# Gated cross-attention and top-2 expert layer on one Trainium2 core: block list in two parts, first 24 expert blocks woven into the end of the attention pipeline

## The chip, the cores and the metric

The kernel runs on one core of one Trainium2 chip. The metric is device time in microseconds (us) for one execution; three runs of the kernel before took 668.56, 669.35 and 670.05 us, median 669.35 us. All data is float32.

## The reference

`x` and `ctx_1024` are (128, 64, 128): 8192 tokens of 128 numbers. Cut to what matters:

```python
x = x + tanh(g_xattn[0]) * xattn(layernorm(x), ctx_1024, ctx_1024, ...)   # 16 heads of 8, rope, softmax over 64 keys
x = x + tanh(g_ffn[0]) * ffn(layernorm(x), ...)

def ffn(x):                                    # 8 experts, top 2, hidden 256
    logits = xt @ gate_w.T + gate_b
    top_v, top_i = top_k(logits, 2)
    h0 = einsum('td,ehd->eth', xt, w0) + b0
    h1 = einsum('td,ehd->eth', xt, w1) + b1
    out_all = einsum('eth,edh->etd', h0 * silu(h1), w2) + b2
    w = softmax(top_v)
    return (w * out_all at top_i).sum over the two
```

Each token goes to two of eight experts, so 16384 (token, expert) rows pass through the expert layer. With the reference's inputs the experts 0 to 7 get 1401, 1266, 4381, 1471, 3562, 2468, 1370 and 465 of them; of the first 52 tiles of tokens (6656 tokens) they get 1158, 1012, 3521, 1145, 2983, 1999, 1155 and 339.

## The kernel before

**Attention pipeline.** The tokens are 64 tiles of 128 (T = 64). `steps` (L77) runs one software pipeline over them, written for every engine: in step k of lap ii each stage works on the tile 8 ii + k - lag, with a lag for each stage (SCORE 6, PROB 7, BACK 8, WO 9, XN2 11, GATE 12, TOP 13, ROUTE 16, PLACE 17, SCATTER 18). The last lap (ii = 7) runs k from 2 to 25, and from k = 14 on the early stages have no tile left: these last twelve steps only drain. Below, "step k" is always a step of this last lap. Each engine executes its part of a step in the order written; engines meet only at semaphores.

**Routing.** Per step, ScalarE (ACT) normalizes a tile into `routed` (L729, stage XN2), TensorE (PE) computes its gate logits (L621), VectorE (DVE) finds the top two, and every fourth step (ROUTE and PLACE, tiles in groups of 4) PE and DVE turn the picks into row numbers in `rows_by_expert`, a DRAM table with a region for each expert; `base` (L1037) holds the next free row of each. GpSimd (POOL) then sends the tile's rows there in step k of SCATTER with two indirect DMAs (L812), one for each of the two experts. `routed` is a ring of 8 tiles, so XN2 waits until the scatter of the tile 8 earlier has landed. POOL also computes, every second step, `rstd` and `shift` of the norms (L828 to L835) and in PLACE steps the softmax weights (L859 to L866).

**Block list.** After the last attention step DVE makes the list of 136 blocks of 128 rows, all of one expert (L1077 to L1117); each block's entry holds its first row, its expert, and a bit that says whether the expert differs from that of the block 8 earlier. SyncE (SP) scatters eight pads (L442), waits for all of the scatters and loads, block by block, the 128 rows (`rows`, L457, 65 KB) and, where the bit is set, the expert's weights (`wall`, L460, 450 KB); both are rings of 8 slots.

**Expert blocks.** `block_steps` (L89) runs another pipeline: PE turns the rows of block n (L644), multiplies by w2 for block n - 3 (L653) and by w1, w0 for block n - 1 (L667); ACT copies the turned rows (L752), applies silu (L760) and weights the result (L766); DVE copies the destinations (L1127), multiplies (L1137) and adds b2 (L1146); POOL sends the 128 results to `results_by_slot` with one indirect DMA (L885). DVE's L1127 of block j waits until the results of block j - 8 have landed. SP loads `rows` of block j when DVE has copied the destinations of block j - 8, and `wall` of block j when DVE has finished the result of block j - 8.

**Last part.** Per group of 4 tiles SP loads both results, DVE adds them, POOL adds them to x and SP stores (L476 to L481, L1159, L900).

## Time and profile before

| | us |
|---|---|
| median of 3 runs | 669.35 (668.56 to 670.05) |
| the profiled execution, its own time | 670.23 |
| its span | 668.4 |
| PE busy | 546.5 (82%) |
| DVE busy | 492.6 (74%) |
| POOL busy | 449.9 (67%) |
| ACT busy | 441.7 (66%) |
| moved by DMA | 86.11 MB, mean 129 GB/s |

Busy time is summed for each engine over the span; engines overlap. The views used further down are the page's table of 40 slices, windows (busy time of each engine in a stretch), the timeline (instructions in order of start: start us, busy us, engine, line, operation), and the groups by line.

### The profile page before, as it was taken

To read this page: it belongs to the slowest core of one execution; us is meant where nothing else is said; L and a number is where in the kernel's file an instruction comes from. 1 tells how busy PE (TensorE), PEld (TensorE's weight loads), DVE (VectorE), ACT (ScalarE), POOL (GpSimd) and SP (SyncE) were. 2 spreads that over 40 slices of the span, in tenths; PEclk is the share of its full clock that TensorE was granted. 3 is DMA by queue.
4 is the path that set the end of the run, shared out by engine and by line. 5 is a ranking of instruction groups with operands and counts; after the bars stand their busy time and mean duration, and the time that the engine had idled before them with its cause. 6 is when DMAs were issued, how large, how long until landed. Compare 5 with 4: busy or idle time off the path is not lost.

```text
span 668.4 us, 23340 instructions
## 1 busy us (share of the span) xinstructions
PE 546.5 (82%) x6379; PEld 448.3 (67%) x6379; DVE 492.6 (74%) x1863; ACT 441.7 (66%) x1215; POOL 449.9 (67%) x643
## 2 busy tenths in 40 slices
PE   1789999999999999999999301999999999999300
PEld 0456777677677777777766201988999999999300
DVE  6478999999999999999998360555666566656332
ACT  1477888888888888888888200666777677776200
POOL 5542457887888888788887764456666666657465
PEclk9899999999999999999999555899999999999755
DMA  3221212323213232121111023897348837589399
GB/s 100 66 66 51 70 51 64 90 64 84 71 61 86 64 86 66 57 75 55 47 41 41 32 64 99 273 318 255 91 116 292 292 93 223 175 289 306 134 326 316
DMA packets 81050, 86.11 MB, mean 129 GB/s; under 512 B 15932, under 2 KB 65503, under 8 KB 81008
## 3 DMA queue, kind: packets, MB, share of 16 engines
q1 hardware_dynamic: 72304, 68.59, 33.9%
q0 software_dynamic: 8448, 16.93, 7.2%
q8 instruction: 21, 0.34, 0.2%
q14 instruction: 21, 0.17, 0.1%
q10 hardware_dynamic: 256, 0.07, 0.1%
HBM read 92.80 MB, written 25.91 MB: 178 GB/s over the span
## 4 chain that ended last, share of the span: by engine, by line
PE 47%; issue 11%; POOL 10%; DMA 10%; DVE 10%; SPq 7%; ACT 3%; ACTq 1%; DVEq 1%; POOLq 0%
PE ps L667 14%; PE ps L653 7%; PE ps L535 5%; PE ps L595 5%; POOL rows_by_expert L812 4%; PE ps L521 4%; DMA k_bd<-results_by_slot 3%; PE ps L579 3%; DMA rows<-rows_by_expert 3%; DMA rows_by_expert<-routed,place_i 2%; SPq L406 2%; DVE peak L982 2%; PE ps L644 2%; PE ps L568 2%; POOL rstd L832 1%
## 5 line engine op out<-in xcount | busy, mean ns | idle before, releaser
L885 POOL DMA_INDIRECT results_by_slot<-yw,home_i x136 | 133.7, 983 | 84.2 <-DVE home_i L1127 66.9
L812 POOL DMA_INDIRECT rows_by_expert<-routed,place_i x128 | 126.9, 992 | 36.9 <-issue 33.2
L667 PE MATMUL ps<-rows_t,wall 128*128 128x128 f32 x1088 | 145.5, 277 | 0.0
L667 PEld LDWEIGHTS ps<-rows_t,wall 128*128 128x128 f32 x1088 | 134.3, 194 | 0.0
L1137 DVE SCALAR_TENSOR_TENSOR act_t<-ps,wall,silu 128x128 f32<-128x128 f32 x272 | 82.9, 346 | 69.6 <-ACT silu L760 65.2
L760 ACT ACTIVATE silu<-ps,wall 128x128 f32<-128x128 f32 x272 | 85.2, 364 | 55.0 <-PE ps L667 54.9
L535 PEld LDWEIGHTS ps<-ident,probs 128*128 128x128 f32 x512 | 54.6, 141 | 56.3 <-issue 37.5
L698 ACT COPY probs_t<-ps 128x512 f32<-128x512 f32 x128 | 68.9, 589 | 30.6 <-PE ps L535 30.5
L653 PE MATMUL ps<-wall,act_t 128*128 128x128 f32 x544 | 84.1, 277 | 1.4 <-DVE act_t L1137 1.4
L982 DVE TENSOR_REDUCE peak<-ps 128x16 f32<-128x1024 f32 x64 | 77.6, 1213 | 5.4 <-PE ps L521 5.2
L989 DVE TENSOR_TENSOR probs<-ps,peak 128x1024 f32<-128x1024 f32 x64 | 78.4, 1224 | 0.2
L521 PE MATMUL ps<-k_bd,q_rot 64*64 64x512 f32 x512 | 70.6, 621 | 9.2 <-DMA k_bd<-k_rot 4.5
L595 PE MATMUL ps<-turned,kq_by_dim 128*128 128x256 f32 x256 | 73.1, 409 | 2.1 <-ACT turned L702 1.4
L736 ACT ACTIVATE probs<-probs 128x512 f32<-128x512 f32 x128 | 72.9, 617 | 0.7 <-DVE probs L989 0.4
L653 PEld LDWEIGHTS ps<-wall,act_t 128*128 128x128 f32 x544 | 71.9, 192 | 2.1 <-DVE act_t L1137 1.8
L535 PE MATMUL ps<-ident,probs 128*128 128x128 f32 x512 | 70.3, 280 | 3.6 <-ACT probs L736 3.4
L644 PE MATMUL ps<-ident,rows 128*128 128x128 f32 x136 | 38.6, 284 | 30.5 <-DMA rows<-rows_by_expert 30.3
L752 ACT COPY rows_t<-ps 128x128 f32<-128x128 f32 x136 | 35.8, 263 | 31.9 <-PE ps L644 31.8
L766 ACT ACTIVATE yw<-y_sb,weight 128x128 f32<-128x128 f32 x136 | 54.3, 399 | 2.0 <-DVE y_sb L1146 2.0
L702 ACT COPY turned<-ps 128x512 f32<-128x512 f32 x75 | 45.1, 601 | 13.4 <-PE ps L549 9.7
L595 PEld LDWEIGHTS ps<-turned,kq_by_dim 128*128 128x128 f32 x256 | 44.0, 191 | 12.2 <-issue 1.4
L961 DVE TENSOR_TENSOR rope_mul<-ps,by_dim 128x512 f32<-128x512 f32 x64 | 44.1, 689 | 10.4 <-PE ps L595 8.3
(135 smaller groups left out, 1056.9 us busy)
## 6 DMA issues: line engine op xcount, KB each, us to landing
wall<-weights_by_expert SPq DMA_DIRECT2D x136, 450.0 KB
rows<-rows_by_expert SPq DMA_DIRECT2D x136, 65.0 KB
k_bd<-results_by_slot SPq DMA_DIRECT2D x16, 512.0 KB, 5.0
x_sb<-in_x SPq DMA_DIRECT2D x64, 64.0 KB, 2.3
ctx_in<-in_ctx SPq DMA_DIRECT2D x64, 64.0 KB
k_bd<-k_rot SPq DMA_DIRECT2D x256, 16.0 KB
out<-x_sb SPq DMA_DIRECT2D x16, 256.0 KB, 4.4
results_by_slot<-yw,home_i POOLq DMA_INDIRECT x136
```

Source lines behind the costliest of these rows:

```text
L521: last = nc.tensor.matmul(score_ps[64 * b:64 * b + 64, u, :], q_rot[rows_u, n, 2 * h + b, :], k_bd[rows_u, n, :, P * h + 64 * b:P * h + 64 ...
L535: last = nc.tensor.transpose(pt_ps[:, u, j * P:(j + 1) * P], probs[:, r, u, 2 * j:2 * j + 2, :].rearrange("p h k -> p (h k)"), ident[:])
L595: last = nc.tensor.matmul(proj_ps[:, 256 * turn:256 * turn + 256], w[:, turn, :], turned[:, r:r + 2, src, :], start=True, stop=True)
L653: last = nc.tensor.matmul(ps[:, 6 + r, 0:D], act_t[:, r, c, :], wall[:, q, 2 * H + c * D:2 * H + (c + 1) * D], start=(c == 0), stop=(c == 1))
L667: last = nc.tensor.matmul(ps[:, 2 * r + w, c * P:(c + 1) * P], wall[:, q, w * H + c * P:w * H + (c + 1) * P], rows_t[:, r, :], start=True, ...
L736: nc.scalar.activation(v, v, ACT.Exp, scale=SCALE).then_inc(exp_done, 1)
L760: nc.scalar.activation(silu[:, r, c, :], ps[:, 2 * r + 1, c * P:(c + 1) * P], ACT.Silu, bias=wall[:, (k - HIDDEN) % 8, WALL - 2 + c:WALL - ...
L812: nc.gpsimd.indirect_dma_start(out=rows_dram, out_offset=bass.IndirectOffsetOnAxis(ap=place_i[:, r, slot:slot + 1], axis=0), in_=routed[:, ...
L885: nc.gpsimd.indirect_dma_start(out=result_dram, out_offset=bass.IndirectOffsetOnAxis(ap=home_i[:, r, :], axis=0), in_=yw[:, r, :], in_offs ...
L982: nc.vector.tensor_reduce(peak[:, r], v, AX.X, ALU.max).then_inc(peak_done, 1)
L989: nc.vector.tensor_tensor(probs[:, r], v, peak[:, r].unsqueeze(3).to_broadcast([P, 2, 8, S]), ALU.subtract).then_inc(shifted, 1)
L1137: last = nc.vector.scalar_tensor_tensor(act_t[:, r, c, :], ps[:, 2 * r, c * P:(c + 1) * P], wall[:, (k - GLU) % 8, WALL - 4 + c:WALL - 3 + c],
```

## The change

Three things are changed. First, the block list is made in two parts. After `base` of tile 51 is known (in PLACE of step k = 9) DVE makes a list of 96 blocks from the full blocks that the first 52 tiles fill: 9, 7, 27, 8, 23, 15, 9 and 2 of them for the experts 0 to 7, of which the first 96 are taken. The other 40 blocks (35 of them live) are listed after the last attention step. The list now lies along the partitions (one block per partition, so DVE's operations are narrow) and SP brings it to one partition by way of DRAM, with two DMAs for each part. Second, the first 24 blocks' steps are written into the attention steps k = 14 to 25, two for each, on PE, ACT, DVE and POOL; they use one PSUM bank for the turned rows (4) and one for results (5). Third, SP loads the first eight walls and rows, then two more laps, before the pads; the pads wait for `pad_ready`, which DVE gives after step 25 and all the woven block steps.

With the counts above, the number of `wall` loads follows from the list: 64 before (19 of them for blocks 0 to 23); with the change 54 in the first 96 blocks (23 of them for blocks 0 to 23) and 39 in the last 40, 93 in all.

```diff
+EARLY_TILES = 52
+EARLY = 96
+WOVEN = 3
-def steps(engine, step):
+def steps(engine, step, block_step):
...
     for k in range(FIRST, LAP + SCATTER):
         step(T // LAP - 1, k)
+        if k >= LAP + SCATTER - 12:
+            for n in range(2 * (k - LAP - SCATTER + 12), 2 * (k - LAP - SCATTER + 13)):
+                block_step(n // 8, n % 8)
 def block_steps(engine, lap):
-    lap(0, 8)
-    with engine.Fori(1, BLOCKS // 8) as ii:
+    with engine.Fori(WOVEN, BLOCKS // 8) as ii:
         lap(ii, 8)
     lap(BLOCKS // 8, BLOCK_DRAIN)
+def rows_bank(ii, k):
+    return 4 if woven(ii) else 4 + k % 2
+def result_bank(ii, r):
+    return 5 if woven(ii) else 6 + r
...
+            def fetch_words(part, first, count):
+                sp.wait_ge(list_ready, part + 1)
+                sp.dma_start(words_dram[first:first + count, :], blk_word[0:count, part:part + 1]).then_inc(words_in, 16)
+                sp.wait_ge(words_in, 32 * part + 16)
+                sp.dma_start(blk_words[:, first:first + count],
+                             words_dram[first:first + count, :].rearrange("b a -> a b")).then_inc(words_in, 16)
+                sp.wait_ge(words_in, 32 * part + 32)
...
+            fetch_words(0, 0, EARLY)
+            sp.wait_ge(w_in2, 48 * E + 16)
...
+            for k in range(8):
+                sp.dma_start(wall[:, k, :], wall_dram[bass.ds(first[k] // 2 % 8 * P, P), :]).then_inc(wall_in[k], 16)
+            for q in range(8):
+                sp.wait_ge(scat[q], 32 * ((EARLY_TILES - 1 - q) // 8 + 1))
+            for k in range(8):
+                sp.dma_start(rows[:, k, :], rows_dram[bass.ds(first[k] // 16, P), :]).then_inc(r_in[k], 16)
+            for lap in range(1, WOVEN):
+                load_blocks(lap, True)
+            sp.wait_ge(pad_ready, 1)
...
+            with sp.Fori(WOVEN, EARLY // 8) as lap:
+                load_blocks(lap, True)
+            fetch_words(1, EARLY, BLOCKS - EARLY)
+            for q in scat:
+                sp.wait_ge(q, 32 * T // 8)
+            sp.wait_ge(pads, 16 * (E + 1))
+            with sp.Fori(EARLY // 8, BLOCKS // 8) as lap:
+                load_blocks(lap, True)
...
                 if block_runs(ii, k, ROWS_T):
-                    if block_runs(ii, k, ROWS_T + 2):
-                        pe.wait_ge(rt_ready, j - 1)
-                    nc.tensor.transpose(ps[:, 4 + k % 2, 0:P], rows[:, k, 0:D], ident[:]).then_inc(rt_done, 1)
+                    if block_runs(ii, k, ROWS_T + 1):
+                        pe.wait_ge(rt_ready, j)
+                    else:
+                        pe.wait_ge(mixed_ready, T)
+                        pe.wait_ge(v_ready, T)
+                    nc.tensor.transpose(ps[:, rows_bank(ii, k), 0:P], rows[:, k, 0:D], ident[:]).then_inc(rt_done, 1)
...
-                    if block_runs(ii, k, RESULT + 2):
+                    if block_runs(ii, k, RESULT + 1) and woven(ii):
+                        pe.wait_ge(yb_done, j)
+                    elif block_runs(ii, k, RESULT + 2):
                         pe.wait_ge(yb_done, j - 1)
...
+                    if isinstance(ii, int) and 4 * g + 4 == EARLY_TILES:
+                        dve.wait_ge(base_s, g + 1)
+                        list_words(count_blocks(0, marks_full, full), full, full, None, 0)
...
+            steps(dve, step, block_step)
             dve.wait_ge(base_s, T // 4)
             nc.vector.tensor_copy(pad_i[:], base[:]).then_inc(pad_ready, 1)
+            n = count_blocks(lst_early, marks, blocks_of)
...
+            list_words(n + 6, left, weight_e, taken[:, 0:1], 1)
```

`count_blocks` is the three operations of L1077 to L1083 of before; `list_words` is 20 further ones, all on 16 numbers a partition or fewer.

Three places show what moves. The first is POOL in steps k = 15 to 19: before, the rows of a tile are sent in pairs (`rows_by_expert`), with the norms in step 16 and the weights in step 17 between them, and eight in a row follow.

```order
260 L812 DMA rows_by_expert<-routed,place_i 66688x130 x4
261 L828 TENSOR_TENSOR neg_mean<-mv,minus_one 128x4
264 L835 TENSOR_TENSOR shift<-neg_mean,rstd 128x4
265 L812 DMA rows_by_expert<-routed,place_i 66688x130 x2
266 L859 TENSOR_TENSOR odds<-odds,one 128x4
269 L866 TENSOR_TENSOR routed<-routed,odds 128x4
270 L812 DMA rows_by_expert<-routed,place_i 66688x130 x8
```

In the changed kernel the same stretch of POOL has the results of woven blocks (`results_by_slot`) behind each pair.

```order
261 L874 DMA rows_by_expert<-routed,place_i 66688x130 x2
262 L946 DMA results_by_slot<-yw,home_i 16384x128
263 L874 DMA rows_by_expert<-routed,place_i 66688x130 x2
264 L890 TENSOR_TENSOR neg_mean<-mv,minus_one 128x4
267 L897 TENSOR_TENSOR shift<-neg_mean,rstd 128x4
268 L946 DMA results_by_slot<-yw,home_i 16384x128 x2
269 L874 DMA rows_by_expert<-routed,place_i 66688x130 x2
270 L921 TENSOR_TENSOR odds<-odds,one 128x4
273 L928 TENSOR_TENSOR routed<-routed,odds 128x4
274 L946 DMA results_by_slot<-yw,home_i 16384x128 x2
275 L874 DMA rows_by_expert<-routed,place_i 66688x130 x2
276 L946 DMA results_by_slot<-yw,home_i 16384x128 x2
```

In all, 21 result scatters (blocks 0 to 20) now stand between the last 24 row scatters. The second place is ACT in step k = 16 of the changed kernel: the exponential of the routing weights (`odds`) stands between silus, and a table load on each side of it; before, the kernel has one table load in this part, ahead of the first silu.

```order
311 L825 ACTIVATE yw<-y_sb,weight 128x128
312 L762 COPY turned<-ps 128x512
313 L789 ACTIVATE routed<-x_sb,shift,rstd 128x2x128
314 L801 ACT_TABLE_LOAD
315 L801 ACTIVATE odds<-gap 128x4
316 L811 COPY rows_t<-ps 128x128
317 L819 ACT_TABLE_LOAD
318 L819 ACTIVATE silu<-ps,wall 128x128 x2
```

Step 20 has the same pair, so there are five loads where there was one. The third place is SP of the changed kernel, where the rows and walls of block 24 and later stand behind the pads (the last four of eight are shown).

```order
215 L396 TENSOR_LOAD pad_i
218 L508 DMA rows_by_expert<-pad_rows 128x130
220 L508 DMA rows_by_expert<-pad_rows 128x130
222 L508 DMA rows_by_expert<-pad_rows 128x130
224 L508 DMA rows_by_expert<-pad_rows 128x130
227 L396 TENSOR_LOAD blk_words
230 L486 DMA rows<-rows_by_expert 128x130
232 L489 DMA wall<-weights_by_expert 128x900
```

Before, the pads were scattered ahead of the loads of block 0; now they stand between those of block 23 and block 24.

## Rows read from the trace of the kernel before

**Rows 1.** The page's 40 slices of 16.7 us: PE's busy tenths and clock

```profile
PE   1789999999999999999999301999999999999300
PEclk9899999999999999999999555899999999999755
```

**Rows 2.** Windows: length, PE, PEld, DVE, ACT, POOL busy (count), clock, DMA share, GB/s

```profile
200.00:300.00 100.00, 97.42 (x1361) 71.93 (x1358) 97.18 (x326) 83.79 (x193) 82.87 (x132) 1.00 0.26 73
420.00:422.00 2.00, 1.81 (x10) 1.52 (x9) 0.61 (x2) 0.76 (x3) 0.00 (x0) 0.50 0.99 349
430.00:460.00 30.00, 27.79 (x239) 26.62 (x237) 18.01 (x95) 20.52 (x75) 18.67 (x19) 1.00 0.94 307
```

**Rows 3.** Timeline of DVE: end of step 9, and the block list's parts

```profile
347.69 0.17 DVE L1070 CAST place_i<-place_f 128x8 int32<-128x8 f32 x1
389.55 0.17 DVE L1076 CAST pad_i<-base 128x8 int32<-128x8 f32 x1
391.27 0.17 DVE L1086 COPY ends<-blocks_of 128x8 f32<-128x8 f32 x1
392.35 1.29 DVE L1097 TENSOR_TENSOR passed<-blk_iota,ends_b 128x1088 f32<-128x1088 f32 x1
```

**Rows 4.** Timeline of POOL: scatters of tiles 51 to 54, 56 and 63, norms, weights

```profile
364.51 0.96 POOL L812 DMA_INDIRECT rows_by_expert<-routed,place_i  x1 [0.30 <-issue]
368.21 1.04 POOL L812 DMA_INDIRECT rows_by_expert<-routed,place_i  x1 [0.82 <-POOL routed L866]
370.54 0.21 POOL L828 TENSOR_TENSOR neg_mean<-mv,minus_one 128x4 f32<-128x4 f32 x1
372.99 1.03 POOL L812 DMA_INDIRECT rows_by_expert<-routed,place_i  x1 [0.63 <-issue]
375.59 0.96 POOL L812 DMA_INDIRECT rows_by_expert<-routed,place_i  x1 [0.30 <-issue]
376.86 0.96 POOL L812 DMA_INDIRECT rows_by_expert<-routed,place_i  x1 [0.31 <-issue]
382.61 0.22 POOL L859 TENSOR_TENSOR odds<-odds,one 128x4 f32<-128x4 f32 x1
385.33 1.04 POOL L812 DMA_INDIRECT rows_by_expert<-routed,place_i  x1 [0.82 <-POOL routed L866]
408.72 0.96 POOL L812 DMA_INDIRECT rows_by_expert<-routed,place_i  x1 [0.30 <-issue]
```

**Rows 5.** Timeline of SP's queue: pads, first loads

```profile
391.52 5.44 SPq L442 DMA_DIRECT2D rows_by_expert<-pad_rows  x8
411.92 0.36 SPq L457 DMA_DIRECT2D rows<-rows_by_expert  x1
413.42 0.33 SPq L457 DMA_DIRECT2D rows<-rows_by_expert  x1
```

**Rows 6.** Timeline of PE: blocks 0, 8, 24, 125 and 135 turned, products at 1.2 GHz

```profile
413.82 0.48 PE L644 MATMUL ps<-ident,rows 128*128 128x128 f32 x1 [25.20 <-DMA rows<-rows_by_expert]
418.76 1.92 PE L667 MATMUL ps<-rows_t,wall 128*128 128x128 f32 x8
421.13 1.06 PE L653 MATMUL ps<-wall,act_t 128*128 128x128 f32 x4
428.74 0.27 PE L644 MATMUL ps<-ident,rows 128*128 128x128 f32 x1
453.91 0.27 PE L644 MATMUL ps<-ident,rows 128*128 128x128 f32 x1
605.19 0.27 PE L644 MATMUL ps<-ident,rows 128*128 128x128 f32 x1
619.70 0.27 PE L644 MATMUL ps<-ident,rows 128*128 128x128 f32 x1
```

**Rows 7.** Timeline of ACT: a table load, and the wait for a scatter's landing

```profile
355.34 0.60 ACT L729 ACTIVATE routed<-x_sb,shift,rstd 128x256 f32<-128x256 f32 x1 [0.63 <-DMA rows_by_expert<-routed,place_i]
417.02 1.28 ACT L760 ACT_TABLE_LOAD   x1
```

More of the change, by code:

```diff
@@ L97, in block, with woven @@
     return 8 * ii + (k - lag)
+def woven(ii):
+    return isinstance(ii, int) and ii < WOVEN
+def rows_bank(ii, k):
+    return 4 if woven(ii) else 4 + k % 2
+def result_bank(ii, r):
+    return 5 if woven(ii) else 6 + r
 def block_runs(ii, k, lag):
@@ L461, in load_blocks @@
                                  cond=code[k] % 2).then_inc(wall_in[k], 16)
-            load_blocks(0, False)
-            with sp.Fori(1, BLOCKS // 8) as lap:
+            fetch_words(0, 0, EARLY)
+            sp.wait_ge(w_in2, 48 * E + 16)
+            first = listed(mybir.EngineType.SP, blk_words, 0, 8, 16 * E * REGION + 15,
+                           "the list is made from counts of rows on the chip, 128 to a block, clamped to the last expert")
+            for k in range(8):
[7 more added lines that the diff above has]
+            sp.wait_ge(pad_ready, 1)
+            for quad in (0, 4):
+                for at in listed(mybir.EngineType.SP, pad_i, quad, 4, (E - 1) * REGION + TOKENS):
+                    sp.dma_start(rows_dram[bass.ds(at, P), :], pad_rows[:]).then_inc(pads, 16)
+            with sp.Fori(WOVEN, EARLY // 8) as lap:
[5 more added lines that the diff above has]
+            with sp.Fori(EARLY // 8, BLOCKS // 8) as lap:
                 load_blocks(lap, True)
@@ L634, in step @@
                     last.then_inc(misc_done, 1)
-            steps(pe, step)
             def block_step(ii, k):
@@ L674, in lap @@
                     block_step(ii, k)
+            steps(pe, step, block_step)
             block_steps(pe, lap)
@@ L741, in step @@
                     nc.scalar.activation(odds[:], gap[:], ACT.Exp).then_inc(odds_s, 1)
-            steps(act, step)
             def block_step(ii, k):
@@ L771, in lap @@
                     block_step(ii, k)
+            steps(act, step, block_step)
             block_steps(act, lap)
@@ L873, in step @@
                     norms(ii, k)
-            steps(pool, step)
             def block_step(ii, k):
@@ L892, in lap @@
                     block_step(ii, k)
+            steps(pool, step, block_step)
             block_steps(pool, lap)
@@ L950, in step @@
+            lst_early = 3 + 6 + 3 + 11
             def step(ii, k):
@@ L1070, in step @@
                     nc.vector.tensor_copy(place_i[:, tiles, :], place_f[:]).then_inc(place_i_s, 1)
-            steps(dve, step)
-            dve.wait_ge(base_s, T // 4)
-            nc.vector.tensor_copy(pad_i[:], base[:]).then_inc(pad_ready, 1)
-            nc.vector.tensor_tensor(fill[:], base[:], bases[:], ALU.subtract).then_inc(lst, 1)
-            dve.wait_ge(lst, 1)
-            nc.vector.tensor_tensor(over[:], fill[:].unsqueeze(2).to_broadcast([P, E, T]),
-                                    marks[:].unsqueeze(1).to_broadcast([P, E, T]), ALU.is_gt).then_inc(lst, 1)
```

164 lines of the change are left out of this document (101 added, 63 removed).

## The prediction

> **What bounds the kernel now.** I read the 40 slices first [rows 1]. PE is at nine tenths until 367 us and again from 417 to 620 us; between the two lie some 46 us in which it stands or runs at half clock (5 in PEclk: 1.2 GHz of 2.4). That gap is what the change works on. Windows tell what bounds each side of it: in the attention part DVE is busy 97.18 of 100 us [rows 2], so anything added to DVE there is paid in full; in the block part PE is, since the turns of blocks 125 and 135 are 14.51 us apart, 1.451 us a block [rows 6]. Inside the gap I read the engines' timelines. POOL sends the rows of tiles 52 to 63 from 368.21 to 409.68 [rows 4], 24 scatters; DVE makes the list from 389.55; SP may load rows only when all scatters have landed and issues the first load at 411.92 [rows 5]; PE turns block 0 at 413.82, block 24 at 453.91, block 135 at 619.70 [rows 6]. From there to the end of the span, 668.4, lie 48.7 us that the change doesn't touch. So the sum has two legs: when block 24 is turned, and how long blocks 24 to 135 take.
>
> **The first list: +4.5 us.** It stands on DVE behind step 9, which ends at 347.9 [rows 3]. Its first three operations and the copy ahead of the additions are those of 389.72 to 391.27, 1.6 us; the additions took 391.27 to 392.35, 1.1 us with that copy [rows 3], 0.9 without; some 14 further operations on 16 numbers or fewer, in seven dependent pairs of about 0.27 us, give 2.0 us. DVE has no idle time there to hide it, so all that follows moves by 4.5 us. The words are then on SP at 352.4; two DMAs, each about 1.9 us from issue to use (411.92 to 413.82, rows 5 and 6), and eight walls of 450 KB follow. 3.7 MB at 307 to 349 GB/s [rows 2] last 11 to 12 us, until about 372: hidden, since PE reaches block 0 only then. But they run beside the scatters of tiles 48 to 51, and ACT already waited for such a landing [rows 7]: 0 to 4 us, I take 0.5, the small end, since that wait was 0.63 us long. Together 5.0: POOL begins tile 52 at 373.2 instead of 368.21 [rows 4].
>
> **The start of the woven steps.** Tile 51's second scatter was issued at 364.51 to 365.47, now to 370.5. Before, PE turned block 0 4.1 us after the last scatter's issue ended (409.68 to 413.82), 0.8 us of it SP reading its list, which is now done earlier; so block 0 is turned at about 374 to 376, I take 375.7 with the walls in the queue. PE had finished step 14 by 372.4 and stands for 3.3 us; its clock goes to half, as it did at the same place before [rows 1].
>
> **POOL's queue.** Every scatter takes 1.27 us with its issue (375.59 to 376.86, rows 4), of either kind, and POOL executes in order. What must be through before the others may finish the woven steps: DVE's last woven step (n = 23) needs the results of block 14 landed. Up to these POOL has the rows of tiles 52 to 60, 18 scatters, and results 0 to 14, 15 scatters: 33 x 1.27 = 41.9 us; the norms of steps 14 and 16, 2 x 2.45 (370.54 to 372.99); the weights of steps 17 and 21, 2 x 2.72 (382.61 to 385.33) [rows 4]. Sum 52.2, so 425.4 if POOL never waits. It waits for the first results: at half clock a woven step is a turn of 0.48, products of 1.92 and of 1.06 us [rows 6], and block 0 has to pass ACT's table load of 1.28 us [rows 7], the steps of attention and three more block steps. Followed through PE, ACT and DVE, its weighted result comes at 387.0, when POOL has been free since 380.4, and that of block 2 at 396.0, 1.7 us after POOL could take it: 8.3 us of waits together. From step 17 on the others are ahead: two blocks at full clock are 2.9 us and the attention remainder under 1 us against POOL's 5.1 us for four scatters. So block 14's results are issued by 433.7 and landed at 436.0 (the 2.3 us that the last scatter took before, 409.68 to SP's start for 411.92); DVE ends its woven part at 437.3.
>
> **The four extra table loads** stand on ACT in steps 16 and 20 and take 1.28 us each [rows 7]; the two of step 16 are in the 396.0 above, those of step 20 lie beside POOL's queue. The Trainium skill (ScalarE: Activation LUTs, "What ACT_TABLE_LOAD costs" and "Rules for kernel authors") speaks against this change: it counts about 2.66 us for each switch to another set, a drain included, and advises to finish one set before the next. By it step 16 would be some 2.7 us longer and the whole 676.3 us; the trace shows the 1.28 us, and the next silu right behind it, so the sum keeps the row.
>
> **From block 23 to block 24.** SP waits for `pad_ready`, and that stands behind DVE's woven steps. Before, pad_i began at 389.55, the eight pads were issued by 396.96 [rows 3, 5], and then come 0.8 us of reading the list and 1.9 us for rows to arrive: 10.1 us. Cover there is none: the rows of block 24 aren't requested earlier, and PE's queue holds nothing else. The second list (about 6 us on DVE) hides behind it, as does POOL's rest. If the pads weren't there, that list would be late next. Block 24 is turned at 437.5 + 10.1 = 447.6, 6.3 us earlier than 453.91.
>
> **Blocks 24 to 135.** PE has stood for some 10 us and starts at half clock again: blocks 0 to 8 took 14.92 us (413.82 to 428.74) instead of 8 x 1.451, +3.3 us. 111 blocks at 1.451 are 161.1 us. Before, 165.8 us (453.91 to 619.70), so 4.7 us of stalls with 45 wall loads. Now the laps to block 95 have 31 loads; I take 2 us. The last 40 blocks have 39 loads, since three to eight blocks of one expert rarely fill eight slots twice. Each block then moves 0.46 MB of wall, 0.067 of rows and 0.066 of results, 0.593 MB. At 349 GB/s (share 0.99) that is 1.70 us a block, at the 307 GB/s of the nearest long stretch (share 0.94, 430 to 460, rows 2) 1.93 us. Bounds: 0 (SP issues a pair in 1.50 us, 411.92 to 413.42, rows 5, and loads run five blocks ahead) and 40 x 0.48 = 19 us; at 349 it is +10. I take 10, because the share of 0.94 includes stretches that waited. The second pair of word DMAs holds SP for 5 to 6 us before these loads and uses up the lead, which is why I leave nothing of it to cover the 10.
>
> **Sum.** 447.6 + 3.3 + 161.1 + 2 + 10 = 624.0 for block 135, against 619.70: +4.3 us, span 672.7, that execution 674.5. The execution that I read took 670.23 us, 0.88 above the median of 669.35, so the median of the changed kernel is 673.6 us. About 0.2% (1.3 us) is what a measurement of this kernel can tell from no change.
>
> **Rivals.**
> - *The prefetch carries the last 40 blocks* (faster). Walls are requested about six block steps ahead, 8.7 us; if the word DMAs are short and the DMA engines reach 349 GB/s and more, 10 becomes 3: 666.6 us. For: in the last stretch before the end blocks 125 to 135 ran at 1.451 with seven loads. Against: 39 in a row outlast any lead. 0.17.
> - *The woven blocks never hold POOL up* (faster). If PE's clock stays up, results are there when POOL comes: the 8.3 us go, 665.3 us. For: PE stands only 3.3 us. Against: it fell to half at this very place. 0.14.
> - *PE stays at half clock through the woven steps* (much slower). A block is then 0.48 + 1.92 + 1.06 = 3.46 us, a step 7.9 with the attention remainder, and PE replaces POOL's 5.1 as the bound; for steps 18 to 23 that is 6 x 2.8 = 17 us: 690 us. It decides as soon as a woven step on PE exceeds POOL's. Against: PE would be busy without a pause, and at that the clock rose within 8 us of block 0 before. 0.12.
> - *The first rows come late and the weaving doesn't fill the gap.* The rows of block 0 queue behind eight walls on SP's queue and PE holds all remaining attention steps behind them; with 5 us more everything shifts: 678.6 us. 0.07.
>
> **How the numbers follow.** My forecast has 0.50: of it 0.38 slower, 0.10 within 0.2%, 0.02 faster (its own range 667 to 681). The two slower rivals add 0.19 to slower, the two faster ones 0.29 to faster and 0.02 to same. Slower 0.57, same 0.12, faster 0.31. The range goes down to both faster rivals with a little of their overlap, 662, and up to the forecast with 4 us of late scatters and 8 us more of the last 40 blocks, 686; the half-clock case lies above it.
>
> **What the changed profile would show.** Right: about 23 more DVE operations behind step 9 and 4.5 us of shift; POOL without idle from step 17 to the end of the woven steps with 1.27 us between scatters, and ACT, PE and DVE idle beside it; five table loads; an empty stretch of 9 to 11 us on PE before block 24 with the pads in it and the clock at half behind it; blocks 96 to 135 at 1.6 to 1.8 us with DMA shares above 0.9. Wrong: block 24 turned before 440 or after 455; the last 40 blocks at 1.45; PE at half clock through the woven steps.

## The result, and the profile after

| | before | changed |
|---|---|---|
| median, us | 669.64 (668.56 to 670.05, 4 runs) | 687.38 (686.24 to 688.32, 4 runs) |
| ratio | | 1.0267 [1.0245, 1.0288] |
| profiled execution, us | 670.23 | 686.24 |
| its span | 668.4 | 684.3 |
| PE busy | 546.5 | 560.0 |
| moved by DMA, MB | 86.11 | 99.52 |

The changed kernel is 2.7% slower: 17.7 us, where 4.3 were forecast. It lies above the range. Block 24 came where it was forecast; what came behind it did not. The page of the changed kernel, two of the 40 slices' lines (17.1 us each):

```profile
PE   1789999999999999999967759489999968999200
PEclk9999999999999999999989789889999998999655
```

The gap of [rows 1] is shallower, but it has two successors: the 4 at 427 to 444 us and the 6 at 547 to 564 us. Windows of the changed kernel (length, PE, PEld, DVE, ACT, POOL busy and counts, clock, DMA share, GB/s) show them from both sides:

```profile
430.00:440.00 10.00, 4.76 (x40) 4.34 (x38) 6.92 (x36) 3.93 (x15) 7.58 (x8) 1.00 0.34 119
440.00:450.00 10.00, 2.60 (x12) 2.58 (x13) 3.11 (x22) 0.47 (x2) 7.78 (x8) 0.54 0.43 117
450.00:557.00 107.00, 105.00 (x913) 103.08 (x912) 66.89 (x350) 75.85 (x281) 67.09 (x70) 0.99 0.67 218
557.00:567.00 10.00, 2.30 (x18) 1.94 (x17) 1.67 (x7) 1.81 (x7) 2.71 (x3) 0.84 0.18 58
567.00:633.00 66.00, 63.14 (x511) 59.92 (x511) 37.43 (x193) 42.33 (x156) 36.21 (x38) 0.97 0.98 344
```

From 557 to 567 us nearly everything is idle, the DMA engines too (share 0.18): a latency, no lack of bandwidth. From 567 on the share is 0.98 at 344 GB/s: there bandwidth binds. The turns on PE tell when (timeline of PE: blocks 0, 23, 24, 95, 96, 135):

```profile
377.94 0.48 PE L698 MATMUL ps<-ident,rows 128*128 128x128 f32 x1 [4.62 <-DMA rows<-rows_by_expert]
...
435.40 0.27 PE L698 MATMUL ps<-ident,rows 128*128 128x128 f32 x1
...
447.40 0.47 PE L698 MATMUL ps<-ident,rows 128*128 128x128 f32 x1 [10.31 <-DMA rows<-rows_by_expert]
...
557.18 0.33 PE L698 MATMUL ps<-ident,rows 128*128 128x128 f32 x1
...
566.59 0.47 PE L698 MATMUL ps<-ident,rows 128*128 128x128 f32 x1 [7.70 <-DMA rows<-rows_by_expert]
...
632.63 0.27 PE L698 MATMUL ps<-ident,rows 128*128 128x128 f32 x1
```

Against [rows 6] block 0 is 35.9 us earlier, block 24 only 6.5, block 135 12.9 us later. SP's queue, which PE waits for at both places (timeline of SP, changed kernel):

```profile
351.73 0.34 SPq L474 DMA_DIRECT2D block_words<-blk_word  x1
358.47 0.28 SPq L476 DMA_DIRECT2D blk_words<-block_words  x1
362.29 1.02 SPq L497 DMA_DIRECT2D wall<-weights_by_expert  x2
...
438.42 5.44 SPq L508 DMA_DIRECT2D rows_by_expert<-pad_rows  x8
445.08 0.36 SPq L486 DMA_DIRECT2D rows<-rows_by_expert  x1
...
552.23 0.33 SPq L486 DMA_DIRECT2D rows<-rows_by_expert  x1
...
553.65 0.35 SPq L474 DMA_DIRECT2D block_words<-blk_word  x1
561.07 0.23 SPq L476 DMA_DIRECT2D blk_words<-block_words  x1
...
564.59 0.38 SPq L486 DMA_DIRECT2D rows<-rows_by_expert  x1
```

Forty words of 4 bytes are 7.42 us on their way out (553.65 to 561.07) and 3.52 back. During these 10.9 us SP can't load for block 96, and PE's lead of loads ends before them. How much lead there was can be read here: the rows of block 95 were requested at 552.23, 4.95 us ahead of its turn. Block 96 was due at 558.63 (block 95's turn and 1.45), 4.98 us behind the start of the fetch, and its rows need 2.00 us to arrive (564.59 to 566.59), so the fetch had 2.98 us before anyone would feel it. 10.94 less 2.98 is 7.96, and block 96 comes 9.41 us behind block 95, 7.96 more than a block takes. The first fetch takes as long (10.56 us from 351.73), but lies beside attention.

POOL's queue in the woven steps (timeline of POOL, changed kernel) waits for the first results, 7.94 us, and then hardly at all (the longest idle time from there to 446 us is 1.30): at 430 us its rows still follow each other at 1.27 us, and tile 63's last row scatter is issued at 446.39, before [rows 4] at 408.72.

```profile
389.04 0.99 POOL L946 DMA_INDIRECT results_by_slot<-yw,home_i  x1 [7.94 <-issue]
390.34 0.97 POOL L874 DMA_INDIRECT rows_by_expert<-routed,place_i  x1 [0.30 <-issue]
...
429.51 0.96 POOL L874 DMA_INDIRECT rows_by_expert<-routed,place_i  x1 [0.30 <-ACT yw L825]
430.77 0.96 POOL L874 DMA_INDIRECT rows_by_expert<-routed,place_i  x1 [0.30 <-issue]
...
446.39 0.96 POOL L874 DMA_INDIRECT rows_by_expert<-routed,place_i  x1 [0.31 <-issue]
...
638.18 0.97 POOL L946 DMA_INDIRECT results_by_slot<-yw,home_i  x1 [3.06 <-ACT yw L825]
639.45 0.97 POOL L946 DMA_INDIRECT results_by_slot<-yw,home_i  x1 [0.30 <-issue]
```

The row at 638.18 is the scatter of block 132, the last in POOL's loop. POOL stands 3.06 us ahead of it; ACT's result, which the row names, had been there since 634.75. The tail behind block 135's turn is 51.7 us, 3.0 longer than before. DVE waits 3.11 us for a result's landing in the woven step n = 20 (the destinations of block 19, which need block 11's results landed) and frees the pads at 436.59; the end of the weave had been forecast for 437.3:

```profile
431.42 0.15 DVE L1201 CAST home_i<-rows 128x1 int32<-128x1 f32 x1 [3.11 <-DMA results_by_slot<-yw,home_i]
...
436.59 0.22 DVE L1232 CAST pad_i<-base 128x8 int32<-128x8 f32 x1
```

### The profile page after: what moved, and what is told of

Same layout as the page of the kernel before. It is cut to its first block, busy times and chain, and to the rows that moved or that the text cites. A ratio compares the mean times of both kernels' runs of the same rounds, so it can differ in the third digit from the quotient of the medians.

```text
span 684.3 us, 23178 instructions
## 1 busy us (share of the span) xinstructions
PE 560.0 (82%) x6379; PEld 458.2 (67%) x6379; DVE 493.8 (72%) x1895; ACT 447.6 (65%) x1219; POOL 448.0 (65%) x644
## 2 busy tenths in 40 slices
DMA packets 85396, 99.52 MB, mean 145 GB/s; under 512 B 16562, under 2 KB 66133, under 8 KB 85350
## 4 chain that ended last, share of the span: by engine, by line
PE 45%; DMA 14%; issue 10%; SPq 10%; DVE 9%; POOL 6%; ACT 4%; ACTq 1%; DVEq 1%; POOLq 0%
PE ps L726 9%; PE ps L647 6%; PE ps L587 6%; PE ps L573 6%; DMA rows<-rows_by_expert 5%; PE ps L709 5%; PE ps L631 3%; DMA k_bd<-results_by_slot 3%; SPq L489 3%; DMA rows_by_expert<-routed,place_i 2%; DVE peak L1101 2%; PE ps L620 2%; SPq L438 2%; POOL rows_by_expert L874 2%; DMA results_by_slot<-yw,home_i 2%
## 5 line engine op out<-in xcount | busy, mean ns | idle before, releaser
L726 PE MATMUL ps<-rows_t,wall 128*128 128x128 f32 x1088 | 148.8, 281 | 0.0
L726 PEld LDWEIGHTS ps<-rows_t,wall 128*128 128x128 f32 x1088 | 137.4, 198 | 0.0
L587 PEld LDWEIGHTS ps<-ident,probs 128*128 128x128 f32 x512 | 56.1, 143 | 55.7 <-issue 35.1
L709 PE MATMUL ps<-wall,act_t 128*128 128x128 f32 x544 | 88.2, 286 | 3.2 <-DVE y_sb L1220 2.6
L709 PEld LDWEIGHTS ps<-wall,act_t 128*128 128x128 f32 x544 | 74.0, 197 | 4.8 <-DVE act_t L1211 3.9
L587 PE MATMUL ps<-ident,probs 128*128 128x128 f32 x512 | 72.0, 285 | 2.7 <-ACT probs L796 2.5
L698 PE MATMUL ps<-ident,rows 128*128 128x128 f32 x136 | 40.8, 300 | 34.2 <-DMA rows<-rows_by_expert 27.7
L1220 DVE TENSOR_TENSOR y_sb<-ps,wall 128x128 f32<-128x128 f32 x136 | 38.5, 283 | 20.9 <-PE ps L709 19.8
```

The costliest lines, as they stand in the source:

```text
L587: last = nc.tensor.transpose(pt_ps[:, u, j * P:(j + 1) * P], probs[:, r, u, 2 * j:2 * j + 2, :].rearrange("p h k -> p (h k)"), ident[:])
L709: last = nc.tensor.matmul(ps[:, result_bank(ii, r), 0:D], act_t[:, r, c, :], wall[:, q, 2 * H + c * D:2 * H + (c + 1) * D], start=(c == 0) ...
L726: last = nc.tensor.matmul(ps[:, 2 * r + w, c * P:(c + 1) * P], wall[:, q, w * H + c * P:w * H + (c + 1) * P], rows_t[:, r, :], start=True, ...
```

## The experiments

Fourteen kernels. "Turn" is the transposition of a block on PE, as in [rows 6]; the tail is the span less the turn of block 135 (before 48.7, changed 51.7). The edits are against the changed kernel unless said otherwise.

### Out of the second fetch's way

```diff
+            sp.wait_ge(list_ready, 2)
+            sp.dma_start(words_dram[EARLY:BLOCKS, :], blk_word[...]).then_inc(words_in, 16)
-            with sp.Fori(WOVEN, EARLY // 8) as lap:
+            with sp.Fori(WOVEN, 5) as lap:
                 load_blocks(lap, True)
-            fetch_words(1, EARLY, BLOCKS - EARLY)
+            sp.wait_ge(words_in, 48)
+            sp.dma_start(blk_words[:, EARLY:BLOCKS], ...).then_inc(words_in, 16)
+            with sp.Fori(5, EARLY // 8) as lap:
+                load_blocks(lap, True)
+            sp.wait_ge(words_in, 64)
```

> The changed kernel, with the fetch of the second list's words taken apart: the words go out to DRAM before lap 3, come back behind lap 4, and SP only waits for them before lap 12. The stretch of 9.4 us between the turns of blocks 95 and 96 is 8.0 us longer than a block. Theory A (SP issues no load while the two small DMAs are under way, 7.1 and 3.3 us): the stretch falls to under 2.5 us and the kernel by 6 to 8 us against the changed one, to about 680 us. Rival B (the stretch is a backlog of wall loads on the DMA engines, and the small DMAs are slow because they queue behind it): the time falls by under 2 us. Under both, the last 40 blocks stay at 1.65 to 1.75 us each.

680.68 us, ratio 1.0183 [1.0139, 1.0227]. The gap at block 96 is gone (559.79, then 561.73). But block 24 turns 5.3 us later, at 452.71. SP, PE and a window of this kernel:

```profile
445.17 0.40 SPq L511 DMA_DIRECT2D block_words<-blk_word  x1
446.80 0.38 SPq L486 DMA_DIRECT2D rows<-rows_by_expert  x1
```

```profile
452.71 0.47 PE L705 MATMUL ps<-ident,rows 128*128 128x128 f32 x1 [14.46 <-DMA rows<-rows_by_expert]
```

```profile
561.70:626.70 65.00, 61.91 (x508) 58.35 (x508) 38.51 (x195) 42.48 (x155) 37.44 (x39) 1.00 0.99 350
```

Its rows were requested at 446.80, right behind the words' write at 445.17, and arrived 5.9 us later, where the changed kernel needs 2.3 (445.08 to 447.40). The only thing issued between the pads and these rows that the changed kernel doesn't have there is a write of 160 bytes. Blocks 96 to 135 still take 65.0 us, at full clock, with the DMA engines at share 0.99: they are slow without a cold start too.

### One word to each 512 bytes

```diff
-        words_dram = nc.dram_tensor("block_words", [BLOCKS, 1], I32, kind="Internal").ap()
+        words_dram = nc.dram_tensor("block_words", [BLOCKS, P], I32, kind="Internal").ap()
...
```

> The changed kernel with the table of words in DRAM spread out, one word in each 512 bytes instead of 4 bytes apart; 40 and 96 words as before. Theory A (the 6.7 to 7.1 us that a write of words needs come from many writes into the same stretch of DRAM): the write lands in 2 to 4 us, the read may take 1 to 2 us longer, the stretch before block 96 shrinks by 2 to 4 us. Rival B (it is the price of one small write from each of 40 or 96 partitions, wherever it goes): it stays at 6.5 to 7.5 us and the time within 0.3% of the changed kernel's.

682.43 us, ratio 1.0201 [1.0183, 1.022]. Timeline of SP in this kernel:

```profile
551.68 0.37 SPq L475 DMA_DIRECT2D block_words<-blk_word  x1
556.35 0.86 SPq L478 DMA_DIRECT2D blk_words<-block_words  x1
559.70 0.37 SPq L488 DMA_DIRECT2D rows<-rows_by_expert  x1
```

The write takes 4.67 us instead of 7.42 (the first one 3.29 instead of 6.74), the gap at block 96 is 6.40 instead of 9.41. So 2.8 to 3.5 us of the write came from the words lying side by side. The fetch now lasts 8.02 us (551.68 to 559.70), it has 3.07 us before it is felt, counted as above, and the gap is 4.95 us above a block: the same sum comes out again. Block 0 turns 2.7 us earlier too (375.24), since the first fetch is shorter, and block 24 2.0 us earlier (445.42). The Trainium skill (DMA: Bandwidth & Descriptors, "Specifications") says that a transfer below 512 B is a read-modify-write. Both layouts write 4 bytes at a time and fall under this alike, so what neighbours in the same 512 B add comes on top of it; why they add it no run here shows.

### The walls

> The changed kernel, with only the first lap of the second list loading weights: 31 of the 39 wall loads of the last 40 blocks are left out, so these blocks multiply by weights of another expert. Theory A (the last 40 blocks run at 1.69 instead of 1.45 us because the DMA engines must bring 39 walls): they fall to 1.45 to 1.5 us, 8 to 9 us faster, about 678.5 us, DMA share in the stretch under 0.5. Rival B (what slows them is the cold restart behind the fetch and SP's issue of pairs): under 3 us. The 3 us that the part behind block 135 grew by: they stay if they belong to code or to POOL, and go if they come from the crowded DMA engines.

681.59 us, ratio 1.0185 [1.0155, 1.0216]. The edit makes `blk_new` of the second list `lap_first` alone. Blocks 96 to 135 take 60.2 us instead of 66.0; what stays above 39 x 1.451 = 56.6 is in the first turns (timeline of PE, blocks 96 to 98, at half clock behind the gap):

```profile
567.55 0.47 PE L698 MATMUL ps<-ident,rows 128*128 128x128 f32 x1 [7.18 <-DMA rows<-rows_by_expert]
...
570.66 0.47 PE L698 MATMUL ps<-ident,rows 128*128 128x128 f32 x1
...
573.59 0.37 PE L698 MATMUL ps<-ident,rows 128*128 128x128 f32 x1
```

So without the late walls 5.8 of the 9.4 us go that the last 39 intervals lie above 1.451, and the half clock, which was there all along, shows with 3.6. The two aren't simply added: in the first kernel of the experiments, which has no gap at block 96, the same blocks had no half clock and took 65.0 us, 8.4 above 56.6. So the walls alone are worth 8.4 us here, and in the changed kernel the cold start lies for the most part beside their transfers and adds 1.1. POOL's idle time ahead of block 132 stays 3.06 us though the DMA engines are at share 0.47 in these 60 us: it is no crowding.

The opposite edit, to the kernel *before* (`blk_new` true for every block, so a wall is loaded for each):

> The kernel before, with the bit that asks for weights set for every block: 136 wall loads instead of 64, nothing else changed. Theory A (a block whose neighbours all load costs 1.69 us instead of 1.45, set by the DMA engines): blocks 24 to 135 go at 1.65 to 1.75 us, 186 to 192 us instead of 165.8, the kernel at 689 to 695 us. Rival B (1.69 in the changed kernel came from its cold restart behind the fetch): under 1.55 a block, below 682 us.

685.67 us, ratio 1.0243 [1.0225, 1.026]: blocks 24 to 135 take 181.0 us instead of 165.8. That is 1.63 us a block at 363 GB/s, less than the 1.65 to 1.75 I had expected, and the time is 3 us under my range: the DMA engines bring somewhat more than the 349 GB/s of the prediction. But it is far from the 1.45 of a kernel bound by PE, and there is no cold start in it. The 15.2 us for 67 further loads (112 against 45) are 0.227 us each. It is no fixed price: 31 loads fewer in the kernel above gave back 0.19 us each.

### A smaller first list, an earlier second list, no table switches

```diff
-EARLY = 96
+EARLY = 40
```

> The changed kernel, with 40 instead of 96 blocks in the first list (the weave and its 24 blocks stay). Wall loads fall from 93 to 72 (23 for blocks 0 to 39, 49 for the rest), and the fetch of the second list's 96 words now stands before block 40. Theory A (walls in a long row cost about 0.24 us each): 21 loads fewer give back 4 to 6 us of the 9.4; the fetch's 8 us stay, moved to block 40; about 682 us. Rival B (the second list must also wait for all scatters, landed at 450 us, and block 40 is reached at 471): no further cost expected; if it shows, the time is above 686.

682.90 us, ratio 1.0217 [1.0184, 1.025]. 72 loads instead of 93, and blocks 24 to 135 take 180.6 us instead of 185.2; the gap is now at block 40 (9.92 us: 470.91, 480.83), as long as before. It follows the fetch wherever that stands.

The next kernel moves the lines from `pad_ready` to the second `list_words` from behind the woven steps into DVE's PLACE of step 21:

> The changed kernel, with pad_ready and the second list made by DVE in step 21 right behind the last change of base, instead of behind all woven steps. Theory A (the 12 us without a turn before block 24 are SP's pads behind pad_ready, and DVE has slack in step 21 because POOL sets the pace): block 24 is turned at 438 to 441 instead of 447.4, and the kernel is 6 to 9 us faster, about 679 us. Rival B (POOL's queue of scatters sets when block 24 can go on): the blocks behind 24 stall on landed results and under 3 us are gained. Rival C (DVE has no slack in step 21): the woven steps end some 5 us later and 2 to 4 us remain.

683.63 us, ratio 1.0226 [1.0199, 1.0254]. DVE makes `pad_i` 17.1 us earlier, but SP issues the pads only 2.4 us earlier than in the changed kernel, since the loads up to block 23 stand ahead of them in its order (DVE, then SP, of this kernel):

```profile
419.49 0.37 DVE L1072 CAST pad_i<-base 128x8 int32<-128x8 f32 x1
```

```profile
436.07 5.50 SPq L508 DMA_DIRECT2D rows_by_expert<-pad_rows  x8
```

And these loads come late, for the list is paid by the steps behind it: DVE is at it until 425.1, block 16 turns 8.74 us behind block 15 (1.84 in the changed kernel), and block 23 4.2 us later (439.56). Block 24 is only 2.1 us earlier (445.27). DVE does idle in the woven steps of the changed kernel (8.37 us busy of the 15 from 420 to 435), but 4.1 of these 6.6 us are waits for landings behind 428, not in step 21.

> The changed kernel with the exponential of the routing weights of the last two groups (tiles 56 to 63, steps 16 and 20) replaced by a copy, so those tokens get wrong weights; ACT then needs one table load instead of five in the woven part. Theory A (POOL sets the pace from step 17 on, and step 16 is behind it by little): under 2 us gained. Rival B (each switch costs the table load and a drain, some 2.7 us, on the path of steps 16 and 20): 5 us or more, block 24 turned before 443.

683.77 us, ratio 1.0207 [1.0186, 1.0227], with a single table load behind 350 us. In the changed kernel ACT's timeline shows the switch:

```profile
389.17 1.28 ACT L801 ACT_TABLE_LOAD   x1
...
390.84 1.28 ACT L819 ACT_TABLE_LOAD   x1
```

Block 24 turns at 448.50 without the four loads, at 447.40 with them; the profiled spans are 684.1 and 684.3. The medians differ by half a percent, which the turns don't show. The kernel further down with eight more instructions on POOL, whose turns are no earlier either, has a ratio of 1.0221, also half a percent under the 1.0267 of the changed kernel; so differences of that size from the changed kernel say nothing here. On the path to block 24 the loads cost nothing, as the forecast had it from POOL's queue.

### Put together

```diff
-EARLY = 96
+EARLY = 40
...
+                    if isinstance(ii, int) and 4 * g + 4 == T:
+                        dve.wait_ge(base_s, T // 4)
+                        nc.vector.tensor_copy(pad_i[:], base[:]).then_inc(pad_ready, 1)
...
+                if isinstance(ii, int) and 8 * ii + k == 22:
+                    second_list()
...
+            load_lap(3)
+            sp.wait_ge(list_ready, 2)
+            sp.dma_start(words_dram[EARLY:BLOCKS, :], ...).then_inc(words_in, 16)
+            load_lap(4)
+            sp.wait_ge(words_in, 48)
+            sp.dma_start(blk_words[:, EARLY:BLOCKS], ...).then_inc(words_in, 16)
```

> The changed kernel with three moves together: 40 blocks in the first list (72 wall loads); pad_ready given by DVE in step 21, the second list made by DVE ahead of woven block step 22, where the trace of the changed kernel shows it waiting for landed results; and the 96 words of the second list fetched in two pieces, out behind lap 3, back behind lap 4. Theory A (the loss is made of SP standing at pads and words and of walls in a row, and each place is separate): block 24 is turned at 438 to 442, blocks 24 to 135 take 169 to 173 us, the end 51 us: span 659 to 666, under the kernel before by 0.4 to 1.4%. Rival B (POOL's queue holds the blocks behind 24, or the list ahead of step 22 delays the weave as it did in step 21): block 24 at 444 or later and a time within 0.3% of the kernel before.

675.18 us, ratio 1.008 [1.006, 1.0099], well above what I had expected. Block 24 turns at 443.52, blocks 24 to 135 take 179.5 us instead of 169 to 173, and block 32 comes 8.80 us behind block 31. SP, DVE, POOL and a window of this kernel:

```profile
449.56 0.33 SPq L516 DMA_DIRECT2D block_words<-blk_word  x1
...
454.31 0.33 SPq L486 DMA_DIRECT2D rows<-rows_by_expert  x1
461.50 0.09 SPq L489 DMA_DIRECT2D wall<-weights_by_expert  x1
```

```profile
452.81 0.28 DVE L1250 TENSOR_TENSOR y_sb<-ps,wall 128x128 f32<-128x128 f32 x1
459.96 0.15 DVE L1231 CAST home_i<-rows 128x1 int32<-128x1 f32 x1 [6.87 <-DMA results_by_slot<-yw,home_i]
```

```profile
453.04 0.97 POOL L955 DMA_INDIRECT results_by_slot<-yw,home_i  x1 [0.30 <-issue]
```

```profile
453.00:460.00 7.00, 2.04 (x19) 1.80 (x17) 0.13 (x2) 1.70 (x6) 2.92 (x3) 0.96 0.78 56
```

DVE waits 6.87 us for the landing of block 24's result, a scatter from another engine's queue that was issued at 453.04, 3.5 us behind the write of the words (449.56). The DMA engines are busy at share 0.78 meanwhile, but move 56 GB/s, where a share of 0.67 moved 218 in the changed kernel: it isn't a load of walls that holds them. To test that the write is the cause, the same kernel with one word in each 512 bytes, and the second list one place earlier:

> The kernel of e5_reordered with two edits: each word of the block table lies in 512 B of its own on its way through DRAM (as in e7_wide_words), and the second block list is computed one place earlier, ahead of woven block step 21. Theory A (the write of 96 words side by side, issued at 449.56, held back the landing of block 24's result, and with it VectorE for 6.87 us before block 32): the turn of block 32 comes without the gap of 8.80, T24 stays at about 443 and blocks 24 to 28 stay bound by GpSimd's queue, so the time falls by 6 to 8 us from 675.2, to 667 to 669 us. Rival B (the landing was late because of wall loads and row fetches beside it): a gap of 5 us or more stays near block 32, and the time is 673 to 676.

664.68 us, ratio 0.9923 [0.9903, 0.9943]: faster than before. The gap at block 32 is gone, and so is that at 24 (block 23 at 438.89, block 24 at 440.61). DVE's waits for a landing behind 440 us are at most 0.82 us. Both edits were made together, so what each is worth isn't separated: that the write made the gap at block 32 is the likeliest reading (such a write made the rows of block 24 late in the first kernel of the experiments, and it is shorter with the words apart), but the second list's earlier place also moves the write to 445.56. Nor is all of block 24's gain of 2.9 us the list's, since words apart alone brought block 24 2.0 us forward.

### Without the weave

```diff
-        if k >= LAP + SCATTER - 12:
-            for n in range(2 * (k - LAP - SCATTER + 12), 2 * (k - LAP - SCATTER + 13)):
-                block_step(n // 8, n % 8)
...
+    lap(0, 8)
-    with engine.Fori(WOVEN, BLOCKS // 8) as ii:
+    with engine.Fori(1, BLOCKS // 8) as ii:
```

> The two block lists and SyncE's order as changed, but no block step is woven into the attention steps: all follow them. Theory A (weaving delays the attention steps as much as it hides of block steps, since VectorE and GpSimd have no room there): block 0 turns at about 394 (before: 413.82, after: 377.94), the last row scatter of attention ends at about 415, block 24 turns at 438 to 442 instead of 447.4, and the time is 677 to 681 us. Rival B (the woven blocks do fill idle time): block 24 turns later than 447.4 and the time is 688 us or more.

682.09 us, ratio 1.0176 [1.015, 1.0201], 0.9 of a percent less than the changed kernel by the ratios, 0.5 by the profiled spans (680.7 and 684.3): little more than the half percent of above. Block 0 turns at 394.40 instead of 377.94, block 24 at 446.48 instead of 447.40: the weave's 16.5 us of head start are used up 24 blocks later. I had expected block 24 at 438 to 442; it is bound by its pads (issued from 437.49) in this kernel too, which stand behind the rows and walls of laps 1 and 2 on SP, and those wait for blocks done. The tail is 49.4.

> No weaving; the first list covers 40 blocks, so that 72 walls are loaded instead of 93; the words of the second list go out ahead of the first lap and come back ahead of the second, one word in each 512 B. Theory A (the weave, the 29 extra walls and the word fetches are what the change pays): block 24 turns at 438 to 442, blocks 24 to 135 take 169 to 173 us against 185.2, no gap of more than 4 us before any turn after block 24, and the time is 659 to 664 us, faster than before by 0.8 to 1.5 %. Rival B (without the weave the first blocks just start later by as much as the fetches save): 669 to 675 us.

661.26 us, ratio 0.9867 [0.9846, 0.9888], the fastest of all: 1.3% faster than before. The pads are issued from 397.39, beside attention; the fetch takes no turn from PE. POOL's queue is what binds in the first blocks here: block 11 turns 9.34 us behind block 10, as DVE waits 7.35 us for the landing of block 0's results, which POOL sends at 415.87, behind attention's last row scatter (414.61). So of the 19.4 us by which block 0 is earlier than before, 10.7 are left at block 24. Windows from block 24 to 96 and on to 135, and two turns on PE:

```profile
443.25:551.32 108.07, 107.21 (x938) 105.42 (x937) 68.62 (x362) 77.16 (x289) 70.71 (x72) 1.00 0.68 217
551.32:609.92 58.60, 57.85 (x509) 56.98 (x508) 37.43 (x197) 41.78 (x157) 38.50 (x40) 1.00 0.80 262
```

```profile
443.25 0.27 PE L704 MATMUL ps<-ident,rows 128*128 128x128 f32 x1
...
609.92 0.27 PE L704 MATMUL ps<-ident,rows 128*128 128x128 f32 x1
```

166.7 us for blocks 24 to 135, less than the 169 to 173 expected and 0.9 above the 165.8 of before. The woven sister (664.68) has block 24 2.6 us earlier, but takes 170.1 for the same blocks and has a tail of 51.7 against 49.6. So with the fetch, the walls and the pads mended in both, the kernel with the weave is 3.4 us slower; where the words are fetched and where DVE makes the second list differ between the two as well.

### Three microseconds on POOL

> The changed kernel with eight more one-element memsets on GpSimd in its setup, which move the place of all later GpSimd instructions by eight. The changed kernel has an idle time of 3.06 us on GpSimd just before the last row scatter, at the exit of its block loop, and a tail of 51.7 us where before has 48.7. Theory A (the idle time depends on where GpSimd's code lies after the loop): the tail is 48.5 to 49.5 and the time falls by about 3 us, to 684. Rival B (it comes from the loop as such, for instance from what waits there): the tail stays at 51 to 52 and the time at 686 to 688.

685.38 us, ratio 1.0221 [1.0196, 1.0246]; the idle time stays, 3.12 us at the scatter of block 132, tail 51.5. Eight instructions further on changes nothing. The next two shift it by 128 (`nc.gpsimd.memset(spare[:, n:n + 1], 0.0)` in a loop), without and with the weave:

> The kernel of e12_no_weave_early40_wide with 128 more one-element memsets on GpSimd in its setup, ahead of the memset of k_bd, where GpSimd then idles 6.46 us (before). All that GpSimd runs later stands 128 instructions further on. Theory A (the idle time of 3.06 us ahead of the third last group of row scatters comes from where that code lies): GpSimd shows a gap of about 3 us somewhere in blocks 132 to 135, where e12 has gaps of 0.31 to 0.47 us, and the tail grows from 49.6 to about 52.5. Rival B (it comes with the weave only): the gaps stay at 0.3 to 0.5 us, the tail at 49.6 and the time at 661 to 662.

664.39 us, ratio 0.9932 [0.9912, 0.9952].

> The kernel of e9_reordered_wide (woven, 664.7 us) with the same 128 memsets. Theory A (place of the code): the idle time of 3.13 us at the exit of GpSimd's block loop goes or moves to another place in the last blocks, and if it goes the tail is 48.7 and the time 661 to 662. Rival B (it comes with the weave only): 3.1 us stay at the same scatter and the time stays at 664 to 666.

668.53 us, ratio 0.9991 [0.9975, 1.0007]. The idle time moved in neither. What I had said of the memsets themselves was wrong: block 0 turned 3.6 and 3.3 us later, so POOL's setup has no room for them. But the unwoven kernels show it in another place: they have the same idle time, at the scatter of block 113. Timeline of POOL, first in the kernel before, then in the unwoven kernel of 661.26 us:

```profile
596.59 0.98 POOL L885 DMA_INDIRECT results_by_slot<-yw,home_i  x1 [3.03 <-ACT yw L766]
```

```profile
586.10 0.98 POOL L952 DMA_INDIRECT results_by_slot<-yw,home_i  x1 [3.03 <-ACT yw L831]
```

All five unwoven kernels, the one before among them, have it at block 113 (3.03 to 3.53 us), and all eleven woven ones at block 132 (3.06 to 3.17). At block 113 POOL has 22 blocks to catch up in, and no turn on PE shows it; at block 132 it stands at the head of the tail, and the woven tails are 51.1 to 51.7 us, the unwoven ones 48.7 to 49.6. That it moves with the weave is shown; what it is isn't. It didn't go with the load on the DMA engines, and it didn't move when POOL's code lay 8 or 128 instructions further on and as many more had been executed.

## Why the prediction was wrong

By its own steps, predicted and measured (us):

| step | predicted | measured |
|---|---|---|
| block 0 turned | 375.7 | 377.94 |
| first results on POOL | 387.0 | 389.04 |
| pads freed, weave ended on DVE | 437.3 | 436.59 |
| block 24 turned | 447.6 | 447.40 |
| block 24 to 95 | 108.3 | 109.8 |
| block 95 to 96 | 1.45 | 9.41 |
| block 96 to 135 | 66.6 | 66.0 |
| tail | 48.7 | 51.7 |
| median less the profiled execution's own time | -0.9 | +1.1 |

The rows from block 24 on, with 0.1 for what lies around the span, add up: -0.2 + 1.5 + 8.0 - 0.6 + 3.0 + 0.1 + 2.0 = 13.8 us, the distance of 687.4 from 673.6.

**Up to block 24** the forecast held. DVE paid the first list in full (tile 52's first scatter at 374.03, 5.8 us later than in [rows 4], forecast 5.0), POOL's queue set the length of the weave, and the pads behind it cost 10.8 us (436.59 to 447.40, forecast 10.1). The clock didn't stay at half (0.82 to 1.00 from 390 to 435 us, in windows of 10 to 15 us), so the rival of 690 us is out; POOL did wait, and the last 40 blocks did slow down, so both faster ones are out too. Where the first fetch was put at 3.8 us and took 10.6 (351.73 to 362.29), attention hid most of it; block 0 turned 2.2 us late, with PE waiting for its rows; with the words apart it turned 2.7 us earlier than that. This is the fourth rival on a small scale, 2.2 us where it had 5, and by block 24 it is gone: the pads were freed 0.7 us earlier than forecast.

**The step that failed** is the sentence that the second pair of word DMAs "holds SP for 5 to 6 us before these loads and uses up the lead". It used the time as a reason to give the last 40 blocks no cover, and charged nothing for the fetch itself. It holds SP for 10.9 us, and the lead, put at 8.7 us, was 5.0, of which 3.0 could be used. Price: 8.0 us. Moving the fetch away removed the gap; the shorter write with the words apart took 3.0 us of it; a smaller first list moved it to block 40. Both sizes were wrong, but the larger fault is that the sum has no term for the fetch: even 5 to 6 us of it, with the lead that the trace shows, would have been 2 to 3 us. The first pair had been sized by a row load (1.9 us each, rows 5 and 6), which isn't its nearest relative: that one reads long rows, this one writes 4-byte words side by side. For the 5 to 6 us of the second pair no row was named at all.

**The tail** was taken as untouched. It grew by 3.0 us, by an idle time that before has too, but 22 blocks from the end. Nothing in the rows read could have told that it would move; but "the change doesn't touch" it was a statement on the code, and the forecast gave it no bound. That the 3.0 us are this idle time is the reading of two equal sizes and one place; no edit removed it.

**Blocks 24 to 95** took 1.5 us more than forecast; which part of the 5.3 us for the cold start and the stalls was too small isn't separated. The last 2.0 us of the 13.8 are how one execution lies to the median, and no forecast has them.

**The last 40 blocks** were priced rightly, and for the reason given: 1.69 us each (66.0 / 39) against 1.70, with the DMA engines at share 0.98 and 344 GB/s. There is a little luck in it: the walls alone are 8.4 us and not 10, and the cold start behind the fetch, for which the sum had nothing, adds 1.1. The Trainium skill's rule on table switches (ScalarE: Activation LUTs, "What ACT_TABLE_LOAD costs") would have made step 16 some 2.7 us longer; the rows have 1.28 us each, and block 24 turned no earlier in the kernel without them.

**What the change as a whole lacks** is room. A head start of 36 us on PE is worth little when POOL's queue is full: in the woven steps POOL sends 24 row scatters and 21 results through one queue, and attention's last row scatter comes 37.7 us later than before (446.39 against 408.72). What did gain, once the fetch, the extra walls and the place of the pads were mended, is the part that moves no work on PE, ACT and POOL: the list in two parts, and with it walls, rows and pads of the first blocks on SP beside attention, 8.7 us (661.26 against the 669.95 of before measured beside it).

## What to carry to other kernels

Before weaving a later stage into an earlier one, look at every engine of the earlier stage: what fills PE's gap must find room in the queues of the others too, and if one of them is full, moving only the loads may gain more. Charge small DMAs that stand on a queue of prefetches with their full latency less the lead that is left when they start (here 10.9 less 3.0 us), read that lead from the trace, and take the price of the DMAs from a transfer of the same shape. Give a part that "isn't touched" a bound as well.

## What the runs showed of the hardware that I had not expected

- A write of 4-byte words side by side from 40 or 96 partitions to DRAM took 7.4 and 6.7 us, with 512 B between the words 4.7 and 3.3.
- Behind such a write other transfers were late, from another queue too: rows of block 24 took 5.9 us instead of 2.3, and DVE waited 6.87 us for a result's landing, with the DMA engines at share 0.78 and 56 GB/s. With the words apart, and the write 4 us earlier, no wait of DVE there was above 0.82 us.
- GpSimd stood once for 3.0 to 3.5 us in the block part of all sixteen kernels, beside its waits for work, at block 113 without the weave and at block 132 with it. The cause is open.
